# Turning the second batch's attention by DMA, later mix and logits, and projections ahead of the gate rows

## The edit

Batch 1's attention is split by rows (into the place of its normalized rows) and turned by DMA, as for batches 2 and 3; its mix moves from after gate product 2 to after gate product 3 and uses banks 0 and 1 in turn in place of banks 4 to 7; statistics, normalization and halves follow one tile later; its router logits move from after up product 5 to after up product 8, and its routing with them. The turning of attention is issued after the load of weight tile 5, the turning of the normalized rows after that of tile 8 instead of 7. In the prologue the gate rows are turned behind the projections of batch 0, and batch 0's rows are loaded behind the gate rows.

```diff
--- before.py
+++ after.py
@@ -51,15 +51,15 @@
     (0, "gate"): [("logits_before", 0)],
     (0, "up"): [("x_low", 0)],
     (0, "down"): [("halves_before", 0)],
-    (1, "gate"): [("attn_lows", 0)],
-    (1, "up"): [("attn", 0), ("attn", 1), ("attn", 2), ("attn", 3)],
-    (1, "down"): [("assign", 0)],
-    (2, "gate"): [("mix", 0), ("mix", 1), ("mix", 2), ("mix", 3)],
-    (2, "up"): [("stats2", 0)],
-    (3, "gate"): [("norm2", 0)],
-    (3, "up"): [("halves", 0)],
-    (5, "up"): [("logits", 0)],
-    (5, "down"): [("route", 0)],
+    (1, "gate"): [("attn_high", 0), ("attn_high", 1)],
+    (1, "up"): [("attn_low", 0), ("attn_low", 1), ("attn_high", 2), ("attn_high", 3)],
+    (1, "down"): [("attn_low", 2), ("attn_low", 3), ("assign", 0)],
+    (3, "gate"): [("mix", 0), ("mix", 1), ("mix", 2), ("mix", 3)],
+    (3, "up"): [("stats2", 0)],
+    (4, "gate"): [("norm2", 0)],
+    (4, "up"): [("halves", 0)],
+    (8, "up"): [("logits", 0)],
+    (8, "down"): [("route", 0)],
 }
 
 
@@ -182,7 +182,7 @@
         gate_ps, up_ps, out_ps = bank[2], bank[3], bank[4:8]
 
         def four_banks(b, stage):
-            return first_two(b) and (b == 0 or stage != "logits") and stage != "assign"
+            return first_two(b) and (b == 0 or stage not in ("logits", "mix")) and stage != "assign"
 
         def att_bank(b, stage, i):
 
@@ -228,14 +228,15 @@
         hx = [a.rearrange("p (t h) -> p t h", t=RT) for a in (hx_even, hx_odd[:, :])]
         hx16 = [a.bitcast(F16).rearrange("p (t h) -> p t h", t=RT) for a in (hx_even, hx_odd[:, :])]
 
-
-        attn_rows = normed_own.rearrange("p t h -> p (t h)").bitcast(F16).rearrange("p (t n) -> p t n", t=RT)
-
         class AttentionPlace:
 
             def __init__(self, ctx_rows, normed, xnT, expo, attn_space):
                 self.ctx_rows, self.normed, self.xnT, self.expo = ctx_rows, normed, xnT, expo
                 self.attnT = attn_space.rearrange("p (a t n) -> p a t n", a=2, t=RT)
+
+
+                self.attn_rows = normed.rearrange("p t h -> p (t h)").bitcast(F16).rearrange(
+                    "p (t n) -> p t n", t=RT)
 
                 front = attn_space.bitcast(F32)
                 self.ctxT = front[:, 0:CC * S].rearrange("p (c n) -> p c n", c=CC)
@@ -394,7 +395,7 @@
         x_row_high, x_row_low = sem("x_row_high"), sem("x_row_low")
         a_row_high, a_row_low = sem("a_row_high"), sem("a_row_low")
         xT_in = [sem(f"xT_in{b}") for b in range(2, B)]
-        aT_in = [sem(f"aT_in{b}") for b in range(2, B)]
+        aT_in = [sem(f"aT_in{b}") for b in range(1, B)]
         hT_in = [sem(f"hT_in{b}") for b in range(1, B)]
         x_in = [sem(f"x_in{s}") for s in range(X_SLOTS)]
         meta_in = [sem(f"meta_in{s}") for s in range(X_SLOTS)]
@@ -463,11 +464,11 @@
 
             sp.dma_start(wqk[:, 0, :], w_q).then_inc(wqk_loaded, 16)
             sp.dma_start(wqk[:, 1, :], w_k).then_inc(wqk_loaded, 16)
-            load_rows(0, x0_loaded)
             sp.dma_start(bqk[:, 0:1], b_q.rearrange("(p a) -> p a", a=1)).then_inc(bqk_loaded, 16)
             sp.dma_start(bqk[:, 1:2], b_k.rearrange("(p a) -> p a", a=1)).then_inc(bqk_loaded, 16)
             sp.dma_start(gw_rows[0:E, :], gate_w).then_inc(gw_loaded, 16)
             sp.dma_start(gw_rows[E:NL, :], shared_gate_w.rearrange("h a -> a h")).then_inc(gw_loaded, 16)
+            load_rows(0, x0_loaded)
             sp.dma_start(place(1).ctx_rows, ctx_in[1].rearrange("(t p) c -> p t c", p=P)).then_inc(ctx1_loaded, 16)
             load_rows(1, x1_loaded)
 
@@ -492,9 +493,9 @@
 
                 sp.wait_ge(energy_done, RT * b + RT)
                 for i in range(RT):
-                    sp.wait_ge(a_row_low, RT * (b - 2) + i + 1)
-                    sp.dma_start(by_tile(place(b).attnT, i), attn_rows[:, i, :],
-                                 transpose=True).then_inc(aT_in[b - 2], 16)
+                    sp.wait_ge(a_row_low, RT * (b - 1) + i + 1)
+                    sp.dma_start(by_tile(place(b).attnT, i), place(b).attn_rows[:, i, :],
+                                 transpose=True).then_inc(aT_in[b - 1], 16)
 
             def turn_h(b):
 
@@ -506,10 +507,13 @@
                     sp.dma_start(by_tile(hT[:, b % 2], i), hx16[b % 2][:, i, 0:2 * H],
                                  transpose=True).then_inc(hT_in[b - 1], 16)
 
-            for j in range(2, 8):
+            for j in range(2, 6):
+                load_unit_tile(j)
+            turn_attention(1)
+            for j in range(6, 9):
                 load_unit_tile(j)
             turn_h(1)
-            for j in range(8, UT):
+            for j in range(9, UT):
                 load_unit_tile(j)
             for q in range(2):
                 load_piece(q)
@@ -714,9 +718,11 @@
 
             def attn_row_high(b, n):
                 act.wait_ge(inv_ready, RT * b + n + 1)
-                if n == 0:
+                if n == 0 and b >= 2:
                     act.wait_ge(x_row_low, b - 1)
-                nc.scalar.activation(attn_rows[:, n, 0:S], place(b).expo[:, n, :], ACT.Copy,
+                elif n == 0:
+                    act.wait_ge(x_turned, KC * b + KC)
+                nc.scalar.activation(place(b).attn_rows[:, n, 0:S], place(b).expo[:, n, :], ACT.Copy,
                                      scale=inv_sum[:, n:n + 1]).then_inc(a_row_high, 1)
 
             def halve_high(b):
@@ -774,8 +780,6 @@
                         exponential(b, i)
                     elif stage == "x_halves":
                         x_row_halve(b)
-                    elif stage == "attn":
-                        attn_high(b, i)
                     elif stage == "attn_high":
                         attn_row_high(b, i)
                     elif stage == "logits":
@@ -969,9 +973,9 @@
                                         ALU.subtract).then_inc(x_row_low, 1)
 
             def attn_row_low(b, n):
-                dve.wait_ge(a_row_high, RT * (b - 2) + n + 1)
-                nc.vector.scalar_tensor_tensor(out=attn_rows[:, n, S:2 * S], in0=place(b).expo[:, n, :],
-                                               scalar=inv_sum[:, n:n + 1], in1=attn_rows[:, n, 0:S],
+                dve.wait_ge(a_row_high, RT * (b - 1) + n + 1)
+                nc.vector.scalar_tensor_tensor(out=place(b).attn_rows[:, n, S:2 * S], in0=place(b).expo[:, n, :],
+                                               scalar=inv_sum[:, n:n + 1], in1=place(b).attn_rows[:, n, 0:S],
                                                op0=ALU.mult, op1=ALU.subtract).then_inc(a_row_low, 1)
 
             def halve_low(b):
@@ -1138,7 +1142,8 @@
             dve.wait_ge(x0_loaded, 16)
             statistics(0, 0)
 
-            gw_ps = bank[5][:, 0:KC * NL].rearrange("p (k e) -> p k e", k=KC)
+            normalize(0, 0)
+            gw_ps = bank[7][:, 0:KC * NL].rearrange("p (k e) -> p k e", k=KC)
             dve.wait_ge(gw_turned, 1)
             nc.vector.tensor_copy(gw3[:, :, 0, :], gw_ps).then_inc(gw_step, 1)
             dve.wait_ge(gw_step, 1)
@@ -1150,7 +1155,6 @@
                                     ALU.subtract).then_inc(gw_step, 1)
             dve.wait_ge(gw_step, 4)
             nc.vector.tensor_copy(gw3[:, :, 2, :], gw_rest[:, 1, :, :]).then_inc(gw_step, 1)
-            normalize(0, 0)
             row_max(0, 0)
             row_max(0, 1)
             scale_attn(0, 0)
@@ -1184,11 +1188,11 @@
             row_max(1, 2)
             row_max(1, 3)
             normalize(1, 0)
-            scale_attn(1, 0)
+            inverse_sum(1, 0)
             for c in range(KC):
                 h_low(c)
-            scale_attn(1, 1)
-            scale_attn(1, 2)
+            inverse_sum(1, 1)
+            inverse_sum(1, 2)
             dve.wait_ge(consts_ready, 3)
             dve.wait_ge(x_rest_loaded, 16 * (B - 2))
 
@@ -1209,9 +1213,6 @@
                             inverse_sum(b, n)
                     elif stage == "attn_low":
                         attn_row_low(b, i)
-                    elif stage == "attn_lows":
-                        for c in range(KC):
-                            attn_low(b, c)
                     elif stage == "mix":
                         add_mix(b, i)
                     elif stage == "stats2":
@@ -1221,7 +1222,7 @@
                     elif stage == "logits":
                         read_logits(b)
                     elif stage == "x_low":
-                        scale_attn(b, RT - 1)
+                        inverse_sum(b, RT - 1)
                         for c in range(KC):
                             x_low(b, c)
                     elif stage == "logits_before":
@@ -1386,16 +1387,20 @@
 
             def mix(b, i):
 
-                if i == 0 and first_two(b):
-                    pe.wait_ge(xlo_ready, KC * b + KC)
-                elif i == 0:
-                    pe.wait_ge(xT_in[b - 2], 16 * RT)
-                    pe.wait_ge(aT_in[b - 2], 16 * RT)
-                elif i >= 2 and not first_two(b):
+                if i == 0:
```

(30 more changed lines are left out.)

## What the kernel has to compute

```
# x: 4 batches x 512 rows x 512; ctx: 4 x 512 x 256; 8 experts, top 2
def xattn(x, ctx):                    # per batch
    q = ctx @ Wq.T + bq;  k = ctx @ Wk.T + bk        # 512 x 128
    attention = softmax(q @ k.T, axis=-1)            # 512 x 512
    return einsum('bln,bmn->blm', x, attention)
x = x + xattn(layernorm(x), ctx)
h = layernorm(x)
probs = softmax(h @ gate_w.T); top 2, normalized     # router
moe = sum over the two chosen experts of w * (silu(h@w_gate) * (h@w_up)) @ w_down    # inner width 352
shared = (silu(h@sw_gate) * (h@sw_up)) @ sw_down     # inner width 1408
return x + moe + shared * sigmoid(h @ shared_gate_w)
```

## The kernel as it stood

| what | value |
|---|---|
| median of 3 runs | 703.13 us (702.78 to 705.14) |
| the profiled execution, its own time | 704.99 us |
| its span | 703.0 us |
| PE busy | 665.5 us (95%) |
| DVE busy | 301.3 us (43%) |
| ACT busy | 224.1 us (32%) |
| POOL busy | 160.9 us (23%) |
| chain that ended last, PE's share | 82% |

### One profiled run, no edit

One profiled execution on the slowest core, in us unless ns is written; L12 is line 12 of the kernel. 1 busy time (PEld: TensorE's weight loads), 2 busy tenths in 40 slices (PEclk: granted clock), 3 DMA queues, 4 the chain that ended last, 5 costly groups with the idle time before them and its releaser, 6 DMA issues.

```text
span 703.0 us, 10241 instructions
## 1 busy us (share of the span) xinstructions
PE 665.5 (95%) x3495; PEld 348.4 (50%) x3540; DVE 301.3 (43%) x699; ACT 224.1 (32%) x341; POOL 160.9 (23%) x133
## 2 busy tenths in 40 slices
PE   7989977999999999999999899999999999999991
PEld 5554433444444444444444344456666666666660
DVE  3999544315432536432559763452222222222220
ACT  2545133212630222630445353432222222222220
POOL 2550360003200003200344700012222222222221
PEclk9999997999999999999999999999999999999996
DMA  8530195132530122530167977346566666656632
GB/s 274 187 104 20 49 301 135 50 109 96 147 60 1 28 64 106 137 61 0 36 200 257 310 255 181 94 107 92 92 92 91 92 93 91 93 90 94 90 46 30
DMA packets 116498, 78.29 MB, mean 111 GB/s; under 512 B 79322, under 2 KB 101082, under 8 KB 116451
## 3 DMA queue, kind: packets, MB, share of 16 engines
q1 hardware_dynamic: 104322, 48.77, 28.2%
q0 software_dynamic: 10544, 27.30, 18.1%
q10 hardware_dynamic: 1584, 1.57, 0.7%
HBM read 32.76 MB, written 27.29 MB: 85 GB/s over the span
## 4 chain that ended last, share of the span: by engine, by line
PE 82%; DVE 7%; DMA 4%; ACT 2%; issue 2%; SPq 2%; POOL 1%; ACTq 0%; POOLq 0%
PE bank L1543 26%; PE bank L1591 20%; PE bank L1558 14%; PE bank L1615 10%; PE bank L1400 4%; PE bank L1357 2%; PE bank L1602 2%; PE bank L1366 1%; SPq L506 1%; DMA hT<-L_ffn_w_gate 1%; DVE arena L1245 1%; DMA hT<-hx_odd 1%; DMA silu_sb<-L_ffn_shared_gate_w 1%; DMA out<-staging,token_blk 1%; DVE stats L900 1%
## 5 line engine op out<-in xcount | busy, mean ns | idle before, releaser
L1543 PE MATMUL bank<-hT,arena 128*128 128x512 f16 x1056 | 238.2, 379 | 4.4 <-DVE prod L1271 4.3
L1543 PEld LDWEIGHTS bank<-hT,arena 128*128 128x128 bf16 x1056 | 102.5, 98 | 131.0 <-DVE prod L1271 6.3
L1591 PE MATMUL bank<-arena,hx_odd 128*128 x936 | 152.1, 312 | 0.3 <-issue 0.3
L1558 PE MATMUL bank<-arena,hidden 128*128 128x512 bf16 x503 | 117.8, 384 | 1.4 <-issue 0.2
L1591 PEld LDWEIGHTS bank<-arena,hx_odd 128*128 128x128 f16 x936 | 91.2, 98 | 50.5 <-issue 3.2
L632 POOL DMA_INDIRECT out<-staging,token_blk x39 | 60.6, 1554 | 172.1 <-ACT staging L879 164.0
L1311 DVE TENSOR_TENSOR hidden<-bank,hidden 128x384 bf16<-128x384 f32 x39 | 21.7, 557 | 154.4 <-ACT hidden L871 154.4
L1558 PEld LDWEIGHTS bank<-arena,hidden 128*128 128x128 bf16 x528 | 52.0, 99 | 64.5 <-issue 5.0
L1615 PE MATMUL bank<-arena,hidden 128*128 (+1 forms) x331 | 78.0, 379 | 2.6 <-DVE hidden L1311 1.5
L879 ACT ACTIVATE staging<-bank,w_blk 128x512 f32<-128x512 f32 x39 | 26.8, 687 | 125.6 <-PE bank L1615 125.6
L1271 DVE TENSOR_TENSOR prod<-silu_sb,bank 128x512 f32<-128x512 f32 x44 | 30.1, 684 | 80.4 <-PE bank L1543 74.8
(11 more groups left out here) (183 smaller groups left out, 539.8 us busy)
## 6 DMA issues: line engine op xcount, KB each, us to landing
staging<-L_ffn_w_gate SPq DMA_DIRECT2D x6, 704.0 KB, 4.8
staging<-L_ffn_w_up SPq DMA_DIRECT2D x6, 704.0 KB, 5.7
arena<-x SPq DMA_DIRECT2D x3, 1024.0 KB, 7.9
out<-arena POOLq DMA_DIRECT2D x3, 1024.0 KB, 4.7
staging<-L_ffn_w_down SPq DMA_DIRECT2D x6, 512.0 KB, 4.0
staging<-L_ffn_sw_gate SPq DMA_DIRECT2D x11, 256.0 KB, 3.1
staging<-L_ffn_sw_up SPq DMA_DIRECT2D x11, 256.0 KB, 3.6
staging<-L_ffn_sw_down SPq DMA_DIRECT2D x11, 256.0 KB, 4.5
```

The source lines that it names most:

```text
L1543: op = nc.tensor.matmul(ps[:, :], weights[:, j, wp, kind, c * P:(c + 1) * P], hT[:, t % 2, hp, c, :], start=(c == 0 and s == 0), stop=(c = ...
L1558: op = nc.tensor.matmul(out_ps[i][:, :], hidden[:, j % 3, hp, i * P:(i + 1) * P], weights[:, j, wp, DOWN, :], start=(j == 0 and s == 0), s ...
L1591: op = nc.tensor.matmul(ps[:, 0:I], xT[:, k % X_SLOTS, xp * KC + c, :], arena[:, bass.ds(at + (part_at(0, part) + wp * low_gap(part) + c * ...
```

## Forecast, written ahead of the run

TensorE was taken to set the pace in block 0. Gains of 10.3 + 1.9 + 1.3 us less 7 us for the new wait and its clock made 6.5 us off 703.1: 696.6 us, range 690 to 702.

## Measured

The kernel now needs 1.6% less time.

The changed kernel took 692.74 us (median of 4 executions, 691.23 to 693.80), the kernel before on the same chip 704.13 us (702.78 to 705.23): ratio 0.9838, 95% interval 0.9809 to 0.9867, or 11.4 us less. The profiled execution took 693.80 us and has a span of 691.8 us, 11.2 us under the 703.0 us of before. PE is busy for 664.0 us (96%), nearly as before.

What follows compares the result with a forecast made beforehand.

Steps and rivals of the forecast that it cites:

- the new wait: Block 0: the mix waits for attention turned by DMA, landing at 75 us: 5 us plus 2 us of lower clock.
- The wait and the clock behind it: Block 0, second batch's logits: the 8.23 us wait and 2.1 us of slower down matmuls go, giving back 10.3 us.
- The 16 transposes of attention: Block 0: attention's transposes on TensorE go, saving 1.9 us.
- The slower time that was feared: Four turnings run one after another at 5 us or more; the mix waits 14 us: about 706 us, chance of slower 0.07.
- The prologue: Before block 0: projections start about 1.8 us earlier without standing for gate rows; 1.3 us counted, VectorE being nearly full.
- The mix on two banks: Block 0: the mix keeps its 10.5 us, as each addition is shorter than a product.
- The turned rows: Block 0: h's turned rows should be there in time for the logits, behind three more tiles of about 7.8 us each.

Runs made afterwards that it cites:

- the rows loaded first: The changed kernel with batch 0's rows again loaded ahead of the biases and gate rows, TensorE's order as changed: 691.58 us, ratio to before 0.9812.

## Afterwards

### Why the prediction was right, and where it was not

The forecast was 696.6 us, range 690 to 702; the time was 692.74 us, 11.4 us less than the 704.13 us of before, where 6.5 us off 703.1 us were forecast. The direction and the main cause were right; the cost of the new wait was far too high.

The main cause of the outcome is the move of the second batch's router logits, and their routing, three tiles later. The logits had stood 8.23 us for their turned rows, and the lower clock of TensorE behind this wait cost 2.4 us more. With these lines alone changed, the kernel took 694.97 us against 705.35 us of before on the same chip, 10.4 us less; with them alone put back into the changed kernel it took 709.37 us, with a wait of 16.37 us.

Point by point:

- The wait and the clock behind it, forecast at 8.2 + 2.1 = 10.3 us: block 0 became 10.85 us shorter with the logits' move alone. With 36 products put into the old wait, the down products behind it ran at 2.54 us for 11, not 4.66 us, and block 0 took 2.07 us less, so the split is as forecast. The Trainium skill ("TensorE: Matmul & The Clock Gate", Part 1) has TensorE's clock throttled by default and released by activity, at 1.2 and 2.4 GHz; the trace agrees, with a granted clock of 0.50 behind the empty wait and 1.00 behind the filled one.
- The 16 transposes of attention, forecast at 1.9 us: each group of PE starts 1.75 us earlier without them (60.70 us to the routing products at 62.45 us before). The attention's whole part, less what the mix is held up, is worth 1.23 us of block 0.
- The new wait of the mix for attention turned by DMA, forecast at 5 us with 2 us of lower clock: this term failed. The mix was held up by 0.4 us (it starts 2.96 us behind the start of products that take 2.59 us), and the clock stayed at 1.00. The forecast had the mix wanted at about 70 us and the last landing at 75 us; measured were 71.0 us and, for the landing, 71.35 us at the latest. VectorE's last low part ended at 67.0 us, not 68, and the landing followed within 4.4 us, where 7 us were allowed. One issue on the Sync queue took 1.3 us, and the last landing came within 2.0 us of the end of its issue; I had gone by 3.50 and 5.76 us for these two, of the turning of h, which runs beside the filling and sending of rows. From the issues in the kernel after, on DVE, then on the Sync queue, then all 12 turnings of attention by their line:

```profile
65.59 1.41 DVE L977 SCALAR_TENSOR_TENSOR arena<-hx_odd,inv_sum,arena 128x512 f16<-128x512 f32 x2
```

```profile
63.90 5.47 SPq L497 DMA_TRANSPOSE arena<-arena  x4
```

```profile
L497 SPq DMA_TRANSPOSE arena<-arena x12: 1232/1330/1343, 63.9 to 293.8; - x12
...
DMA to landing us min/median/max: 3.1/3.2/3.5
```

  The four issues begin as the first rows are ready and overlap VectorE's work on the next ones. The last begins at 68.0 us and ends at 69.4 us; 3.2 to 3.5 us from its beginning are 71.2 to 71.5 us, and the mix starts at 71.35 us. In the three other profiles with this turning the mix starts 0.3 to 0.4 us behind the products ahead of it as well, each time 3.2 to 3.3 us behind the last issue's beginning. So it most likely starts on the landing, though the profile names no releaser: the placement has no slack, and costs 0.4 us. The slower time that was feared, with turnings of 5 us or more one after the other, did not come: the four issues took 5.47 us together.
- The prologue, forecast at 1.3 us, as a start of the projections 1.8 us earlier less what VectorE would hold back. The projections began 1.5 us earlier (8.37, before 9.87 us) and also ran 1.6 us shorter, at a granted clock of 1.00, before 0.70, which the forecast had left out. TensorE ended the first energies 2.5 us earlier, of which VectorE, starting its statistics at 11.01 us in place of 9.60 us, let only part through: block 0 began 0.33 us earlier in the pair of profiles, 1.4 us on average over six (at 46.69 and 47.95 us in the changed order, at 48.28 to 49.59 us in the old). The reason for counting less than TensorE gains was right. That the size agrees with the average of six profiles is partly luck, and the spread leaves it open.
- The mix on two banks was to keep its 10.5 us: it took 10.52 us.
- The turned rows were to be in time three tiles later: with the logits alone put back they were waited for until 115.06 us; the changed kernel asks at 123.15 us. In that run block 0 began 1.3 us earlier than in the changed kernel, so some 7 us of slack are left.

The sum as it came out at the landmark behind block 0, the first routing product of block 1, counted from start to start: the wait 8.39 us (24 products from 96.32 us on, at 5.18 us, then nothing until 109.89 us), the clock behind it 2.36 us, the transposes 1.75 us, less 0.4 us for the mix, make 12.1 us inside block 0, where 12.08 us were measured; with 0.33 us of prologue it is 12.41 us. About 1 us of it went again by the end, not through the change's own work but through the clock in block 3.

### What to carry to other kernels

A consumer that waits on a chain of other engines and DMA is best moved behind work that is ready anyway: here two lines of a schedule brought nine tenths of the gain (10.85 of 12.08 us in block 0). A producer and its consumer have to be moved together: with the mix and the attention's turning moved but not the logits, the kernel was slower than before, 709.37 against 705.35 us. A DMA's duration is to be taken from a stretch with the load that it will meet: the same kind of turning took three times as long to land beside the sending of rows as on an idle DMA (9.8 against 3.3 us).

### What the runs showed of the hardware that was not expected

The turning DMAs: in block 0 of the kernel after, those of attention, with a DMA share of 0.01 in the 4 us ahead of them, landed 3.2 to 3.5 us from the beginning of their issue; those of h, of the same size, beside the filling and sending of rows, 7.5 to 10.5 us, with a median of 9.8 us (7.5 us in the kernel before). The issues stretch too, on the Sync queue:

```profile
97.53 14.46 SPq L507 DMA_TRANSPOSE hT<-hx_odd  x4
```

14.46 us for four, against 5.47 us for those of attention.

Short waits sometimes cost the clock. In block 3 PE waits 2.37 or 2.38 us for a product at the same place in all kernels. Behind it 12 products took 2.76 us in the profiles of the kernel before, of the filled wait, of the logits put back and of the rows loaded first, but 4.17 us in the kernel after and 4.45 us with the logits moved alone and with the prologue put back. PE's timeline of the kernel before, then of the kernel after:

```profile
392.83 2.76 PE L1543 MATMUL bank<-hT,arena 128*128 128x512 f16 x12 [2.37 <-DVE prod L1271]
395.43 2.75 PE L1558 MATMUL bank<-arena,hidden 128*128 128x512 bf16 x12
```

```profile
380.49 4.17 PE L1546 MATMUL bank<-hT,arena 128*128 128x512 f16 x12 [2.38 <-DVE prod L1272]
384.46 3.08 PE L1562 MATMUL bank<-arena,hidden 128*128 128x512 bf16 x12
```

The granted clock was 0.50 from 382.5 to 384.5 us in the kernel after, and 1.00 at the same place of the kernel before. These products and the next group lost 1.7 us by it, the lead lost behind block 0; 0.75 us came back further on, beside it a wait of 0.57 us that only the kernel before shows. The turning of h in the prologue shows the same: behind waits of 2.40 to 2.62 us its 16 transposes took 2.03, 2.03, 2.79, 2.97, 3.35 and 3.61 us in six profiles, and 2.03 us behind the 1.55 us of the kernel after. The same Part 1 of the Trainium skill's "TensorE: Matmul & The Clock Gate" says that the chip's watch over TensorE's activity runs freely and isn't reset when a kernel starts; equal waits with unequal clocks agree with that, though no run here isolates it. Differences of 1 to 2 us between single profiles of this kernel are therefore no sign of a change.
